# Context tiles turned in 32x32 blocks by VectorE, their low parts subtracted by GpSimd

### Which function is being tuned?

```python
# x (16, 64, 512), ctx_1024 (16, 1601, 512), 16 heads of 32, all fp32
q = (layernorm(x) @ Wq.T).reshape(B, SQ, H, 32)
kv = (ctx_1024 @ Wkv.T).reshape(B, SKV, 2, H, 32)
k, v = kv[:, :, 0], kv[:, :, 1]
att = softmax(einsum("bxhd,byhd->bhxy", q, k) * 32 ** -0.5)
x = x + einsum("bhxy,byhd->bxhd", att, v).reshape(B, SQ, 512) @ Wout.T + bout
# then x + mixer(layernorm(x)), then x + experts(layernorm(x))
```

### Which lines change?

The DMA of a context tile is cut into four parts, one for each quarter of 128 features, and puts them on 32 partitions each in 512-byte pieces. VectorE transposes 32x32 blocks from the ring into a new buffer cT in SBUF with two places; ScalarE copies cT to cT_hi, and GpSimd subtracts to get cT_lo. The features come to lie in another order over the partitions, so the setup's transposes of Wkv pick their columns with a stride of four. TensorE no longer turns context tiles, and the bank rotation holds keys and values alone. The orders of ScalarE and VectorE change as listed.

```diff
-PE_STEPS = [("scores", 0), ("mix", 0), ("turn", 0), ("keys", 0), ("probs", 0), ("turn", 1), ("keys", 1), ("probs", 1), ("probs", 2), ("turn", 2),
-            ("values", 0), ("probs", 3), ("turn", 3), ("values", 1)]
-ACT_STEPS = [("turn", 0), ("exp", 0), ("products", 0), ("exp", 1), ("exp", 2), ("keys", 0), ("turn", 1), ("exp", 3), ("high", 0),
-             ("keys", 1), ("high", 1), ("high", 2), ("turn", 2), ("values", 0), ("high", 3), ("turn", 3), ("values", 1)]
-DVE_STEPS = [("max", 0), ("max", 1), ("max", 2), ("max", 3), ("turn", 0), ("keys", 0), ("turn", 1), ("low", 0), ("keys", 1),
-             ("low", 1), ("low", 2), ("turn", 2), ("values", 0), ("low", 3), ("turn", 3), ("values", 1)]
+PE_STEPS = [("scores", 0), ("mix", 0), ("keys", 0), ("probs", 0), ("keys", 1), ("probs", 1), ("probs", 2), ("values", 0), ("probs", 3), ("values", 1)]
+ACT_STEPS = [("exp", 0), ("products", 0), ("exp", 1), ("exp", 2), ("turn", 0), ("keys", 0), ("turn", 1), ("exp", 3), ("high", 0),
+             ("keys", 1), ("turn", 2), ("high", 1), ("high", 2), ("values", 0), ("turn", 3), ("high", 3), ("values", 1)]
+DVE_STEPS = [("max", 0), ("max", 1), ("max", 2), ("max", 3), ("flip", 0), ("flip", 1), ("keys", 0), ("flip", 2), ("low", 0), ("keys", 1),
+             ("flip", 3), ("low", 1), ("low", 2), ("values", 0), ("low", 3), ("values", 1)]
...
     def load(self, sp, b, i):
         place, n = self.loads % RING, TOKENS[i]
+        before = self.landed[self.loads - RING] if self.loads >= RING else 0
+        whole, parts = n // BLOCK, 0
+        for a in range(NB):
+            rows, cols = slice(BLOCK * a, BLOCK * a + BLOCK), slice(P * a, P * a + P)
+            sp.dma_start(self.ring[place][rows, 0:whole * P].rearrange("t (n f) -> t n f", n=whole),
+                         self.context[b, i * P:i * P + whole * BLOCK, cols].rearrange("(n t) f -> t n f", t=BLOCK)).then_inc(self.ctx_in[place], 16)
+            parts += 1
+            if n % BLOCK:
+                sp.dma_start(self.ring[place][BLOCK * a:BLOCK * a + n % BLOCK, whole * P:whole * P + P],
+                             self.context[b, i * P + whole * BLOCK:i * P + n, cols]).then_inc(self.ctx_in[place], 16)
+                parts += 1
+        self.landed.append(before + 16 * parts)
         self.loads += 1
-        sp.dma_start(self.ring[place][0:n, :], self.context[b, i * P:i * P + n, :]).then_inc(self.ctx_in[place], 16)
...
                 src, row = PIECE[i][0:2]
                 for c in range(DC):
-                    mm = pe.transpose(ps[i % 4][:, c * P:(c + 1) * P], src[:, row, c * P:(c + 1) * P], ident[:, :])
+                    piece = src[:, row, :].rearrange("p (f c) -> p c f", c=DC)[:, c, :] if src is wkv else src[:, row, c * P:(c + 1) * P]
+                    mm = pe.transpose(ps[i % 4][:, c * P:(c + 1) * P], piece, ident[:, :])
                 mm.then_inc(turned, 1)
...
+        cT = sb("cT", [P, 2, DC, P])
...
+        def turned_at(part, n):
+
+            t = TURNED[n][1]
+            return part[:, :, t * P:t * P + TOKENS[t] + TOKENS[t] % 2]
+
+        def flipped_at(n):
+            t = TURNED[n][1]
+            return cT[:, n % 2, :, 0:TOKENS[t] + TOKENS[t] % 2]
...
-                    sp.wait_ge(filled, before("turn", n - RING) + 1)
+                    sp.wait_ge(flipped, n - RING + 1)
...
+            def turned(n):
+
+                pool.wait_ge(cT_hi_done, n + 1)
+                pool.tensor_tensor(turned_at(cT_lo, n), flipped_at(n), turned_at(cT_hi, n).bitcast(F32), ALU.subtract).then_inc(cT_lo_done, 1)
+                pool.wait_ge(cT_lo_done, n + 1)
...
-            pool.memset(cT_hi[:, :, NTILE * P - P + TOKENS[-1]:NTILE * P - P + TOKENS[-1] + 1].bitcast(F32), 0.0).then_inc(zeroed, 1)
-            pool.memset(cT_lo[:, :, NTILE * P - P + TOKENS[-1]:NTILE * P - P + TOKENS[-1] + 1].bitcast(F32), 0.0).then_inc(zeroed, 1)
             pool.memset(qb_hi[:, :, :].bitcast(F32), 0.0).then_inc(zeroed, 1)
             pool.memset(qb_lo[:, :, :].bitcast(F32), 0.0).then_inc(zeroed, 1)
-            pool.wait_ge(zeroed, 4)
+            pool.wait_ge(zeroed, 2)
             load_q(0)
             load_q(1)
+            for n in range(FIRST):
+                turned(n)
             for gp in range(QRING - 1):
                 queries(gp)
+            pool.wait_ge(qb_done, 8 * (QRING - 1))
+            for i in range(PERIODS):
+                for n in turned_in(0, i):
+                    turned(n)
             for gp in range(ALL_PAIRS):
                 if gp:
                     pool.wait_ge(o_done, gp)
+                for n in turned_in(gp // PERIODS + 1, gp % PERIODS):
+                    turned(n)
...
-            def turn(n):
-
-                b, i = TURNED[n]
-                tok = TOKENS[i]
-                pe.wait_ge(ctx_in[n % RING], 16 * (n // RING) + 16)
-                out = bank_of(before("turn", n))
-                for d in range(DC):
-                    mm = pe.transpose(out[:, d * P:d * P + tok], ring[n % RING][0:tok, d * P:(d + 1) * P], ident[0:tok, 0:tok])
-                mm.then_inc(filled, 1)
...
-                pe.wait_ge(low_done, before("turn", s // 2 * NTILE + CHUNKS[i][-1]) + 1)
+                pe.wait_ge(cT_lo_done, s // 2 * NTILE + CHUNKS[i][-1] + 1)
...
-                act.wait_ge(filled, before("turn", n) + 1)
-                act.activation(turned_to(cT_hi, n), turned_out(n), ACT.Copy).then_inc(high_done, 1)
+                b, t = TURNED[n]
+                act.wait_ge(flipped, n + 1)
+                if b:
+                    i = [x for x in range(PERIODS) if t in CHUNKS[x]][0]
+                    act.wait_ge(filled, before("values", 2 * b - 1, i, 1) + 1)
+                act.activation(turned_at(cT_hi, n), flipped_at(n), ACT.Copy).then_inc(cT_hi_done, 1)
...
-                dve.wait_ge(high_done, before("turn", n) + 1)
-                dve.tensor_tensor(turned_to(cT_lo, n), turned_out(n), turned_to(cT_hi, n).bitcast(F32), ALU.subtract).then_inc(low_done, 1)
+            def flip(n):
+
+                b, t = TURNED[n]
+                blocks = -(-TOKENS[t] // BLOCK)
+                dve.wait_ge(places.ctx_in[n % RING], places.landed[n])
+                if n >= 2:
+                    dve.wait_ge(cT_lo_done, n - 1)
+                dve.transpose(cT[:, n % 2, :, 0:blocks * BLOCK].rearrange("p c (n t) -> p n c t", n=blocks),
+                              ring[n % RING][:, 0:blocks * P].rearrange("p (n i c) -> p n c i", n=blocks, c=DC)).then_inc(flipped, 1)
```

More of the change, by code:

```diff
@@ L40 @@
 LATE = ALL_PAIRS - PERIODS
+BLOCK = 32
+NB = P // BLOCK
 TURNS = [[0, 2, 2, 2], [3, 2, 2, 0]]
@@ L72 @@
             KEY_SLOTS[_s, _q, _i] = _free.pop(0)
-USES = {("turn", n): n for n in range(FIRST)}
-for _s in range(STEPS):
+USES = {}
+for _s in range(2 * B):
     for _i in range(PERIODS):
         for _what, _k in PE_STEPS:
-            if _what == "turn" and _k < len(TURNED_IN[_s, _i]):
-                USES["turn", TURNED_IN[_s, _i][_k]] = len(USES)
-            elif _what in ("keys", "values") and _s < 2 * B:
+            if _what in ("keys", "values"):
                 USES[_what, _s, _i, _k] = len(USES)
@@ L92, in __init__ @@
         self.ctx_in = [ctx.enter_context(nc.semaphore(f"ctx_in{i}")) for i in range(RING)]
+        self.landed = []
     def load(self, sp, b, i):
         place, n = self.loads % RING, TOKENS[i]
+        before = self.landed[self.loads - RING] if self.loads >= RING else 0
[10 more added lines that the diff above has]
+        self.landed.append(before + 16 * parts)
         self.loads += 1
-        sp.dma_start(self.ring[place][0:n, :], self.context[b, i * P:i * P + n, :]).then_inc(self.ctx_in[place], 16)
 def setup(nc, wkv_hi, wkv_lo, ident, places, x, Wq, Wkv, q_dram, disp):
@@ L305, in attention @@
         filled, high_done, low_done = sem("filled"), sem("high_done"), sem("low_done")
+        flipped, cT_hi_done, cT_lo_done = sem("flipped"), sem("cT_hi_done"), sem("cT_lo_done")
         zeroed, q_in, qb_done = sem("zeroed"), [sem("q_in0"), sem("q_in1")], sem("qb_done")
@@ L500, in mix @@
                 mm.then_inc(av_done, 1)
-            pe.wait_ge(zeroed, 4)
-            for n in range(FIRST):
-                turn(n)
             for s in range(2 * B):
                 for i in range(PERIODS):
-                    turns, gp = list(turned_in(s, i)), PERIODS * (s - 1) + i
+                    gp = PERIODS * (s - 1) + i
                     for what, k in PE_STEPS:
-                        if what == "turn" and k < len(turns):
-                            turn(turns[k])
-                        elif what == "keys":
+                        if what == "keys":
                             keys(s, i, k)
@@ L530, in _ @@
                 mix(gp)
[L532 to L538, removed]
         def keys_out(s, i, k, sub):
@@ L616, in high @@
                 ins.then_inc(e_hi_done, 1)
-            act.wait_ge(zeroed, 4)
             for n in range(FIRST):
@@ L650, in _ @@
         def _(dve):
-            def turned(n):
```

(11 more changed lines are left out.)

### What does the profiler show before the change?

How to read it: one execution, slowest core, us unless ns; L and a number is a source line. 1 busy time by engine, 2 the same in 40 slices (tenths; PEclk the granted TensorE clock), 3 DMA queues, 4 the chain that set the end, 5 groups by cost and what they waited for, 6 DMA issues and landing times. The chain is left out here.

```text
span 2387.7 us, 41352 instructions
## 1 busy us (share of the span) xinstructions
PE 2249.3 (94%) x16124; PEld 2177.3 (91%) x16124; DVE 1303.1 (55%) x2655; ACT 1179.5 (49%) x3158; POOL 545.1 (23%) x1417
## 2 busy tenths in 40 slices
PE   7999999999999999999999999999999584599995
PEld 6999999999999999999999999999999353599995
DVE  5566666666666666665666566656665378200002
ACT  2465666566555666566655665556555330111110
POOL 2122222222222222222222222222222156100001
PEclk9999999999999999999999999999999896799998
DMA  5111111111011102011111111111100430477673
GB/s 212 43 41 25 45 30 37 30 36 39 28 39 28 43 27 48 25 41 34 41 26 41 31 40 30 36 34 32 39 14 8 141 124 0 144 248 258 240 261 101
DMA packets 96913, 163.49 MB, mean 68 GB/s; under 512 B 14912, under 2 KB 25664, under 8 KB 96592
## 3 DMA queue, kind: packets, MB, share of 16 engines
q1 hardware_dynamic: 90576, 149.83, 20.0%
q0 software_dynamic: 6144, 11.02, 2.1%
HBM read 145.02 MB, written 15.79 MB: 67 GB/s over the span
## 5 line engine op out<-in xcount | busy, mean ns | idle before, releaser
L658 DVE TENSOR_TENSOR k<-proj,k 64x384 fp32r<-64x384 f32 (+1 forms) x512 | 293.2, 573 | 394.2 <-ACT k L585 390.7
L430 PE MATMUL proj<-wkv_hi,cT_hi 128*128 128x256 f32 (+1 forms) x1664 | 490.4, 295 | 0.0
L431 PE MATMUL proj<-wkv_lo,cT_hi 128*128 128x256 f32 (+1 forms) x1664 | 469.6, 282 | 0.0
L432 PE MATMUL proj<-wkv_hi,cT_lo 128*128 128x256 f32 (+1 forms) x1664 | 469.5, 282 | 0.0
L430 PE MATMUL proj<-cT_hi,wkv_hi 128*128 128x384 f32 (+1 forms) x1024 | 369.8, 361 | 0.6 <-DVE cT_lo L653 0.5
L598 ACT ACTIVATE e<-s_ps,neg_max 128x384 f32<-128x384 f32 (+1 forms) x512 | 301.2, 591 | 109.7 <-DVE neg_max L672 105.8
L432 PE MATMUL proj<-cT_hi,wkv_lo 128*128 128x384 f32 (+1 forms) x1024 | 353.1, 345 | 0.0
L431 PE MATMUL proj<-cT_lo,wkv_hi 128*128 128x384 f32 (+1 forms) x1024 | 351.6, 343 | 0.0
L406 POOL TENSOR_TENSOR o<-av 128x64 f32<-128x64 f32 x128 | 40.9, 320 | 1309.2 <-ACT av L609 1280.4
L430 PEld LDWEIGHTS proj<-wkv_hi,cT_hi 128*128 128x128 f32 (+1 forms) x1664 | 311.2, 187 | 0.6 <-DVE cT_lo L653 0.6
L431 PEld LDWEIGHTS proj<-wkv_lo,cT_hi 128*128 128x128 f32 (+1 forms) x1664 | 311.5, 187 | 0.0
(11 more groups left out here) (180 smaller groups left out, 3550.7 us busy)
## 6 DMA issues: line engine op xcount, KB each, us to landing
w<-in_L_ffn_W_dram SPq DMA_DIRECT2D x64, 1024.0 KB, 7.8
ring<-in_ctx_dram SPq DMA_DIRECT2D x192, 256.0 KB
q<-q_dram POOLq DMA_DIRECT2D x128, 32.0 KB, 3.0
o_dram<-o SPq DMA_DIRECT2D x64, 64.0 KB, 1.7
ob<-o_dram SPq DMA_DIRECT2D x16, 256.0 KB, 4.0
disp<-zeros SPq DMA_DIRECT2D x1, 2560.0 KB, 16.3
xin<-disp SPq DMA_DIRECT2D x8, 320.0 KB, 7.1
eout<-y POOLq DMA_DIRECT2D x8, 320.0 KB, 3.1
```

The source lines that it names most:

```text
L430: pe.matmul(out, w_hi, m_hi, start=first, stop=False)
L431: pe.matmul(out, w_hi, m_lo, start=False, stop=False)
L432: return pe.matmul(out, w_lo, m_hi, start=False, stop=last)
L658: ins = dve.tensor_tensor(keys_to(s, i, k, sub, 1), keys_out(s, i, k, sub), keys_to(s, i, k, sub, 0).bitcast(F32), ALU.subtract)
```

### How long did it take before?

| what | value |
|---|---|
| time, median of 3 | 2391.29 us (2388.94 to 2392.73) |
| the profiled execution's own time | 2389.42 us |
| its span | 2387.7 us |
| TensorE busy | 2249.3 us (94%) |
| VectorE busy | 1303.1 us (55%) |
| ScalarE busy | 1179.5 us (49%) |
| GpSimd busy | 545.1 us (23%) |
| mean granted TensorE clock | 0.974 |
| context transposes on TensorE | from 49.7 to 1768.1 us |

### What happened to the run time?

The edit saved 3.0% of the run time.

The changed kernel takes 2320.86 us (median of four runs, 2318.37 to 2321.60) against 2392.01 us before: 71.2 us less, a ratio of 0.9703 with a 95% interval of 0.9686 to 0.9720. The prediction was 2331 us, with a range of 2310 to 2362 us. The profiled execution took 2318.37 us, its span is 2316.6 us, which is 71.1 us under the span before.

A forecast was written before the change was run, and what follows sets the result against it. The prediction took TensorE, busy for all 400 us from 1000 to 1400 us, to bound the attention stage. Its terms summed to 77 - 12 - 5 = 60 us saved, so 2331 us, with a range of 2310 to 2362 us.

The forecast's parts named there:

- TensorE sets the pace: Attention stage, 1000 to 1400 us: TensorE busy all 400 us at clock 1.00, so work taken from it is time gained.
- The turns were worth 77 us: TensorE in attention: dropping the 832 context transposes saves 0.37 us for each of 208 tiles, 77 us.
- The start costs 12 us: Attention's start: first keys wait for GpSimd's eight queue issues and three subtractions, next tiles behind 24 query operations; about 12 us.
- ScalarE costs 5 us: Attention periods with three tiles: ScalarE, turning nothing while waiting for the maxima, comes close to the period's length; about 5 us.
- VectorE's block transpose at 0.6 to 0.9 us: VectorE in attention: trades its 674 ns subtraction for a block transpose of as many elements, estimated at 0.6 to 0.9 us.
- GpSimd's subtraction at 1.3 us: GpSimd in attention: takes over the 512-element subtraction at an estimated 1.3 us, adding 2 us to 3.4 per 14 us period.

### Why was the prediction right, and which of its terms were off?

**The main cause.** The kernel is 71.2 us faster (2392.0 to 2320.9 us) because TensorE, which was busy for 1679 of the 1680 us between 60 and 1740 us, no longer makes the 832 transposes of the context tiles. With equal transposes put back on TensorE, whose results nobody reads, and all else as changed, the kernel took 2401.4 us: 80.5 us came back, and the ratio to the kernel before was 1.0042. Counting the 1024 matmuls that multiply the high part of the tiles with the high part of the keys' weights (the keys matmuls below), eight in each of the 128 periods, from the 49th to the last the kernel before and the kernel with the transposes put back both took 1713.0 us, and the changed kernel 1634.1. So the shorter rotation of the PSUM banks and the new orders of the other engines gave nothing there and cost nothing; the 9.7 us that the put-back kernel is slower than the kernel before are the new start.

**TensorE sets the pace: right.** In the stretch from 1000 to 1400 us it was busy for 400 us before and is after, at a granted clock of 1.00, its level of 2.4 GHz.

**The turns were worth 77 us: right in kind, too small.** In the middle of the attention 16 periods with 26 tiles took 226.2 us before and 215.5 after, so a turned tile was worth 0.41 us; the forecast was 0.37. The four transposes themselves keep TensorE 0.36 us, or 0.22 for a tile of 65 tokens; the rest is the slower start of the matmul behind them, which I had given to too few of the turns. The 205 turns between the first and the last keys were worth 84.3 us.

**The start costs 12 us: right in size, in part by luck.** Between the first and the last keys the time fell by 76.8 us only (1783.6 to 1706.8), so 7.5 of the 84.3 us were lost again, and the first keys come 5.8 us later: 13.3 us. The kernel with the transposes put back shows the same start by itself: its last keys come 12.8 us later than before the change. Of the 7.5 us, two waits for GpSimd are 4.2, and 12 matmuls whose starts are 0.32 us apart instead of 0.17 are 1.8. That last part was not in the forecast. After TensorE had stood idle for 12.9 us, its granted clock was 0.50 (1.2 GHz) between 59 and 63 us, where it was 1.00 before the change:

```profile
59.00:63.00 4.00, 3.61 (x11) 3.61 (x12) 1.11 (x2) 0.63 (x1) 3.24 (x11) 0.50 0.44 121
```

The Trainium skill, "TensorE: Matmul & The Clock Gate", section "Part 1: The HAM clock gate", says that the chip passes fewer of TensorE's clock pulses when it has lately been little busy, down to half; the rows agree. With GpSimd's first subtractions put ahead of its queue issues, and its query work last, the kernel took 2313.7 us: 7 of the 13 us were the order of GpSimd's list alone.

**ScalarE costs 5 us: wrong.** The step said that ScalarE, which no longer copies tiles while it waits for the maxima, would come close to its limit in periods with three tiles. It cost nothing that the runs show: with the new order and equal transposes put back, the 1713.0 us from the 49th keys matmul to the last were those of the kernel before, and in the changed kernel TensorE waited for ScalarE's exponentials for 0.8 us between 100 and 1750 us. Over the whole run the largest sum of such waits was 6.3 us before and 6.3 us after. ScalarE worked 254 of 400 us, and its wait for the maxima of the scores grew from 20.7 to 79.9 us, while the 66 us of waiting for TensorE's turns vanished. The idle time moved, and enough stayed.

**VectorE's block transpose at 0.6 to 0.9 us: wrong, without effect.** It took 1.09 us for 512 elements in each partition and 0.83 us for 384, so 2.05 ns for each further element. The Trainium skill, "Vector Engine (DVE) Microarchitecture Reference", section "3.8 The reshape front-end and per-opcode configuration", says of the transposing array that it sustains one element per cycle per lane; this fp32 transpose with its stride of four on the reading side ran at half the rate of VectorE's subtractions of the values in the same trace (0.69 us for 512 elements, 0.42 for 256, so 1.04 ns for each further one), and the measurement decides. With the block transposes left out the kernel took 2316.5 us, 4 us less, with overlapping intervals: 216 us of work were nearly all hidden behind TensorE.

**GpSimd's subtraction at 1.3 us: right.** It took 1.25 us in the mean, 260 us in all, outside the start without a wait of TensorE for it.

**What the part of GpSimd is worth, which the prediction did not ask.** With the subtraction on VectorE instead, the kernel took 2328.4 us, 7.6 us more than the changed kernel. The first keys came 3.2 us earlier, but from the 49th keys matmul to the last it took 19.9 us longer in the profiled execution (1654.0 against 1634.1 us), which was 5.7 us above the kernel's median, with VectorE busy for 311 of 400 us and its low parts of the probabilities late for the next scores. With VectorE's block transposes then left out as well, 8 us (by the medians) to 13 us (by the profiles) of this went away and 6.7 us stayed, at 264 of 400 us of VectorE's time. What these last are, the subtraction's place in VectorE's fixed order or something else, stays open.

The sum, with what was measured: 84.3 - 13.3 - 0 = 71.0 us, against 77 - 12 - 5 = 60 us. The start's 13.3 us are what the first term leaves; the put-back kernel gives 12.8 independently. The two misses, 7 us on the turns and 5 us on ScalarE, went the same way, the start took back 1, and the time lay 10 us under the predicted one, inside the range.

### What carries over to other kernels?

Where one engine is busy for all of a stretch and the waits of that engine are near zero, work taken from it is gained at its spacing on that engine, with the slower start of what follows it, and idle time that appears or moves on the others costs nothing. Then look at the start and at the tail: a new chain through a third engine is paid there once, and the order of that engine's first instructions decides how much. The mean load of an engine with a fixed order does not tell whether it holds up the others: here VectorE at 70% was hidden with block transposes in its order, while at 78% with the subtractions added it cost 20 us in the profile, and at 66% with the subtractions alone it still cost 7. Look for whose result comes last at the end of a period.

### What did the runs show of the hardware?

GpSimd and VectorE slowed each other when both subtracted with both operands in SBUF. In the kernel with the low parts on VectorE:

```profile
1029.73 0.77 DVE L664 TENSOR_TENSOR cT_lo<-cT,cT_hi 128x512 fp32r<-128x512 f32 x1 [0.92 <-ACT cT_hi L582]
1030.03 1.81 POOL L406 TENSOR_TENSOR qb_lo<-q,qb_hi 32x64 fp32r<-32x64 f32 x4
...
1031.75 0.69 DVE L664 TENSOR_TENSOR cT_lo<-cT,cT_hi 128x512 fp32r<-128x512 f32 x1
```

VectorE's subtraction took 0.77 us beside GpSimd's and 0.69 us alone, and GpSimd's four took 1.81 us, where they take 1.48 us in the changed kernel; the mean of one in the stretch from 1000 to 1400 us rose from 315 to 379 ns. Over that whole kernel GpSimd's 170 such subtractions that overlap one of VectorE's tile subtractions took 498 ns in the mean, the other 342 took 314; without the block transposes it was the same, 499 and 315. VectorE's own of 512 elements took 734 ns beside GpSimd's query work and 688 apart from it. In the kernel before, where VectorE's tile subtraction reads one operand from PSUM, GpSimd's took 320 ns beside it and 315 apart, VectorE's own 692 and 690. In the changed kernel GpSimd's long subtraction, two operands in SBUF as well, slowed nothing on VectorE, whose subtractions have one operand in PSUM: 573 ns for one of the keys before and 574 after, 562 and 561 ns for a maximum. The Trainium skill, "GPSIMD Engine Reference", section "1. Specifications", names contention with VectorE instructions that have two SBUF inputs; the rows agree, and here it is worth tenths of a microsecond a period.

GpSimd's subtraction took 1.29 us for 512 elements in each partition and 0.75 us for 264, so 2.17 ns for each further element. The same page, section "3.1 Elementwise — side-by-side cycle accounting", gives about 2.6 cycles an element at 1.2 GHz, which is 2.17 ns; the runs agree.

The context DMAs in 512-byte pieces instead of 2 KB rows, 183,864 packets in all against 96,913, left no wait of TensorE and the same DMA share of 0.14 in the middle of the attention.
